# Two-layer graph attention: one exponential in natural rows, transposed blocks moved between quadrants by DMA, and a new order of the slot

### Which function is being tuned?

```python
qkv = (x @ Wqkv + bqkv).reshape(b, n, 3, h, dh)
qkv = jnp.transpose(qkv, (2, 0, 3, 1, 4))
q, k, v = (qkv[0], qkv[1], qkv[2])
mask = adj + jnp.eye(n, dtype=adj.dtype) > 0
scores = jnp.einsum('bhnd,bhmd->bhnm', q, k) * (1.0 / sqrt(dh))
scores = jnp.where(mask[None, None], scores, jnp.finfo(scores.dtype).min)
attn = jax.nn.softmax(scores, axis=-1)
y = jnp.einsum('bhnm,bhmd->bhnd', attn, v)
y = jnp.transpose(y, (0, 2, 1, 3)).reshape(b, n, e)
out = y @ Wproj + bproj
# per layer: x = layernorm(x + out)
```

### Which lines change?

The exponential runs on whole rows in one instruction, so that sums of rows need no exchange between halves. VectorE transposes 32 by 32 blocks into a new tile `t_p`, and eight DMAs of 64 KB each put the blocks into the quadrants where `ps_y` reads them. In TensorE's slot the values come first, then the transposition of the next x, then the query and key tiles; the scores always stand behind `ps_y`. VectorE keeps the next x (`xt_l`) at the end of the slot before, ahead of the statistics. The residual rows are loaded two slots ahead.

```diff
-        t_s = sb("t_s", [P, H * NODES])
+        t_p = sb("t_p", [P, HALVES, H, Q])
...
-        p_t = sb("p_t", [P, H, NODES])
+        p_t = sb("p_t", [P, HALVES, H, Q])
...
+        MOVES = 2 * HALVES * HALVES * LOADED
...
+            def shuffle():
+                for b in range(2):
+                    for nh in range(HALVES):
+                        for mh in range(HALVES):
+                            r_n, r_m = Q * (HALVES * b + nh), Q * (HALVES * b + mh)
+                            sp.dma_start(p_t[r_m:r_m + Q, nh, :, :], t_p[r_n:r_n + Q, mh, :, :]
+                                         ).then_inc(shuffled, LOADED)
...
                 if s.has(1):
-                    sp.wait_ge(out_ready, s.count(0) + Z_CREDIT)
+                    sp.wait_ge(t_ready, s.count(2))
                     sp.sem_inc(passed, 1)
...
+                    sp.wait_ge(pv_done, s.count(1))
+                    sp.sem_inc(passed, 1)
+                    shuffle()
...
-            def slot(s):
-                next_tiles(s, QKA[s.p])
-
-                if s.k == 0:
-                    pe.wait_ge(wv_low, 2 * s.layer + 2)
-                if not v_ahead(s, 0):
-                    values(s, 0)
-                next_tiles(s, QKM[s.p])
-
+            def next_x(s):
                 if s.has(AHEAD) and s.pair(AHEAD)[0] > 0:
...
                     transpose_x(s.k % 4)
 
-
-                late = bool(QKM[s.p])
-                if not late:
-                    next_scores(s)
+            def slot(s):
+                if s.k == 0:
+                    pe.wait_ge(wv_low, 2 * s.layer + 2)
+                if not v_ahead(s, 0):
+                    values(s, 0)
+                next_x(s)
+                next_tiles(s, QKA[s.p])
+                next_tiles(s, QKM[s.p])
                 pe.wait_ge(v_kept, s.count(1) + V_CREDIT)
-                pe.wait_ge(pt_ready, s.count(1))
+                pe.wait_ge(shuffled, s.count(1, MOVES))
...
                 last.then_inc(pv_done, 1)
-                if late:
-                    next_scores(s)
+                next_scores(s)
                 next_tiles(s, QKB[s.p])
...
+            def exp(b):
+                nc.scalar.activation(e_s[b][:], e_s[b][:], ACT.Exp, scale=SCALE).then_inc(exp_done, 1)
...
             def invert_sum(b, steps):
-
-                nc.vector.reduce_sum(red[:], e_s[b][:].rearrange("p (c m) -> p c m", m=Q), axis=AX.X).then_inc(dve_step, 1)
-                across_halves(steps)
+                nc.vector.reduce_sum(row_sum[:], rows_of(e_s[b]), axis=AX.X).then_inc(dve_step, 1)
+                dve.wait_ge(dve_step, steps)
                 nc.vector.reciprocal(row_inv[:], row_sum[:]).then_inc(inv_ready, 1)
 
             def transpose_p(b):
-                nc.vector.transpose(p_t[:], e_s[b][:].rearrange("p (h c) -> p h c", h=H)).then_inc(pt_ready, 1)
+                for mh in range(HALVES):
+                    last = nc.vector.transpose(t_p[:, mh, :, :], rows_of(e_s[b])[:, :, mh * Q:(mh + 1) * Q])
+                last.then_inc(t_ready, 1)
...
             def slot(s):
                 b = s.k % 2
...
+                if s.has(1):
                     dve.wait_ge(exp_done, s.count(2))
-                    invert_sum(1 - b, steps)
+                    invert_sum(1 - b, s.count(2, SOFTMAX_STEPS))
                 dve.wait_ge(yh_kept, s.count(1))
                 nc.vector.tensor_tensor(by_graph(y_l), y_of(ps_y), by_graph(y_h).bitcast(FP32),
                                         ALU.subtract).then_inc(yl_kept, 1)
                 if s.has(2):
                     dve.wait_ge(s_done, s.count(3))
-                    add_mask()
-                    subtract_max(s.count(3), steps + 3)
+                    add_mask(b)
+                    find_max(b, s.count(3))
+                if s.has(1):
+                    dve.wait_ge(normed, s.count(2))
+                    dve.wait_ge(shuffled, s.count(1, MOVES))
+                    transpose_p(1 - b)
+                if s.has(2):
+                    subtract_max(b, s.count(2, SOFTMAX_STEPS) + 1)
...
                 nc.vector.tensor_tensor(x_res[b][:], ps_zt[:], x_res[b][:], ALU.add).then_inc(z_ready, 1)
+                if s.has(1) and not v_ahead(s, 1):
+                    keep_v(s, 1)
+                if s.has(AHEAD + 1):
+                    keep_next_xl(s, 1)
                 dve.wait_ge(z_ready, s.count(1) + Z_CREDIT)
                 nc.vector.bn_stats(stats[:], x_res[b][:]).then_inc(var_ready, 1)
```

More of the change, by code:

```diff
@@ L122, in gnn_kernel @@
         z_out = [sb(f"z_out{b}", [P, E]) for b in range(2)]
-        red = sb("red", [P, H * HALVES])
-        red_x = sb("red_x", [P, H * HALVES])
         row_max = sb("row_max", [P, H])
-        row_sum = sb("row_sum", [P, H * HALVES])
-        row_inv = sb("row_inv", [P, H * HALVES])
+        row_sum = sb("row_sum", [P, H])
+        row_inv = sb("row_inv", [P, H])
         stats = sb("stats", [P, 6])
@@ L171, in gnn_kernel @@
         normed = sem("normed")
-        pt_ready = sem("pt_ready")
+        t_ready = sem("t_ready")
+        shuffled = sem("shuffled")
         yh_kept = sem("yh_kept")
@@ L183, in gnn_kernel @@
         V_CREDIT = YL_CREDIT = Z_CREDIT = 1
-        SOFTMAX_STEPS = 4
+        SOFTMAX_STEPS = 2
+        MOVES = 2 * HALVES * HALVES * LOADED
         POOL_STEPS = 3
@@ L312, in _ @@
                 sp.dma_start(b_p[:, layer, :], weights[layer][3].unsqueeze(0).to_broadcast([P, E])).then_inc(bias_in, LOADED)
-            sp.dma_start(x_res[0][:], sources[0][0:P, :]).then_inc(res_loaded[0], LOADED)
+            for m in range(2):
+                sp.dma_start(x_res[m][:], sources[0][m * P:(m + 1) * P, :]).then_inc(res_loaded[m], LOADED)
             sp.dma_start(idn[:], ident).then_inc(ident_in, LOADED)
@@ L323, in _ @@
                 load_x(0, m * P, m % 4)
+            def shuffle():
[5 more added lines that the diff above has]
+                                         ).then_inc(shuffled, LOADED)
+            sp.wait_ge(t_ready, 1)
+            shuffle()
             def slot(s):
@@ L352, in slot @@
                 if s.has(1):
-                    sp.wait_ge(out_ready, s.count(0) + Z_CREDIT)
+                    sp.wait_ge(t_ready, s.count(2))
                     sp.sem_inc(passed, 1)
[L355 to L360, removed]
+                    sp.wait_ge(pv_done, s.count(1))
+                    sp.sem_inc(passed, 1)
+                    shuffle()
+                if switch and s.k == UNROLL - 1:
+                    sp.wait_ge(wv_low, 2 * s.layer + 3)
+                    load_w(s.layer + 1, P1)
                 sp.wait_ge(out_ready, s.count(1) + Z_CREDIT)
@@ L365, in slot @@
                              ).then_inc(stored[s.k % 2], LOADED)
[L367 to L371, removed]
+                if s.has(2):
+                    layer, row = s.pair(2)
+                    if layer > 0:
+                        sp.wait_ge(stored[s.k % 2], s.ring(2 - PAIRS, 2, 1))
+                        sp.sem_inc(passed, 1)
+                    sp.dma_start(x_res[s.k % 2][:], sources[layer][bass.ds(row, P), :]
+                                 ).then_inc(res_loaded[s.k % 2], LOADED)
+            run_slots(sp, slot, loops=LOOPS - 1)
             for b in range(2):
@@ L495, in slot @@
                                                     v_s[s.k % 2][rows, DH * h:DH * h + DH],
-                                                    p_t[rows, place(g, hh), :],
+                                                    p_t[rows, :, place(g, hh), :],
                                                     start=True, stop=True)
                 last.then_inc(pv_done, 1)
-                if late:
-                    next_scores(s)
+                next_scores(s)
                 next_tiles(s, QKB[s.p])
@@ L604, in slot @@
                 switch = s.fixed and s.j == LOOPS and s.layer + 1 < LAYERS
+                if s.has(AHEAD):
+                    keep_next_xh(s)
+                if switch and s.k == UNROLL - 1:
+                    act.wait_ge(v_done, PAIRS * (s.layer + 1))
+                    split_w(s.layer + 1, V0)
+                    split_w(s.layer + 1, V1)
                 keep_tiles(s, QKA[s.p])
@@ L611, in slot @@
                     split_w(s.layer + 1, K1)
[L612 to L617, removed]
                 act.wait_ge(pv_done, s.count(1))
@@ L627, in slot @@
                     act.wait_ge(shifted, s.count(3))
-                    exp(s.k % 2, (0,))
-                    exp(s.k % 2, (1,))
+                    exp(s.k % 2)
             run_slots(act, slot, between=split_w_proj)
@@ L634, in _ @@
         def _(dve):
[L635 to L644, removed]
@@ L646, in add_mask, with rows_of @@
-            def add_mask():
-                nc.vector.tensor_tensor(t_s[:].rearrange("p (h c) -> p h c", h=H),
-                                        ps_s[:].rearrange("p (h c) -> p h c", h=H),
+            def rows_of(e):
+                return e[:].rearrange("p (h c) -> p h c", h=H)
```

(51 more changed lines are left out.)

### What does the profiler show before the change?

How to read it: one execution, slowest core, us unless ns; L and a number is a source line. 1 busy time by engine, 2 the same in 40 slices (tenths; PEclk the granted TensorE clock), 3 DMA queues, 4 the chain that set the end, 5 groups by cost and what they waited for, 6 DMA issues and landing times.

```text
span 1945.4 us, 55526 instructions
## 1 busy us (share of the span) xinstructions
PE 1786.8 (92%) x22784; PEld 1418.1 (73%) x22784; DVE 1382.8 (71%) x2196; ACT 1072.0 (55%) x1681; POOL 663.3 (34%) x784
## 2 busy tenths in 40 slices
PE   6889989999899998999898999999999999999996
PEld 5677777777777777777676777777777777777774
DVE  3677776777767677777776767777767777767676
ACT  4555555555456555555655555555565655655643
POOL 2233333333333333332544333333333333333334
PEclk9899999999999999999999999999999999999998
DMA  5011111111111111122221111111111111121111
GB/s 181 26 58 51 50 60 57 50 51 56 60 51 50 52 65 50 50 66 83 72 72 61 50 53 64 51 60 56 51 57 61 50 66 51 50 67 51 45 40 44
DMA packets 67072, 113.80 MB, mean 58 GB/s; under 512 B 8864, under 2 KB 17184, under 8 KB 66848
## 3 DMA queue, kind: packets, MB, share of 16 engines
q1 hardware_dynamic: 66848, 110.27, 17.3%
HBM read 76.69 MB, written 33.55 MB: 57 GB/s over the span
## 4 chain that ended last, share of the span: by engine, by line
PE 59%; DVE 19%; ACT 14%; issue 6%; DMA 1%; SPq 1%; POOL 0%; POOLq 0%; ACTq 0%; DVEq 0%
PE ps_qk L380 11%; ACT e_s L544 11%; PE ps_qk L381 10%; PE ps_qk L382 10%; PE ps_zt L380 4%; PE ps_zt L382 4%; PE ps_zt L381 4%; PE ps_v L382 4%; PE ps_v L381 4%; PE ps_v L380 4%; DVE row_max L656 3%; DVE t_s L658 3%; DVE t_s L647 3%; DVE xt_l L672 3%; ACT xt_h L532 3%
## 5 line engine op out<-in xcount | busy, mean ns | idle before, releaser
L544 ACT ACTIVATE e_s<-t_s 32x512 f32<-32x512 f32 x1024 | 644.0, 629 | 351.1 <-DVE t_s L658 340.7
L380 PE MATMUL ps_qk<-xt_h,wqk_l 128*128 128x512 f32 x1024 | 430.9, 421 | 78.1 <-DVE xt_l L672 70.6
L381 PE MATMUL ps_qk<-xt_l,wqk_h 128*128 128x512 f32 x1024 | 418.6, 409 | 0.0
L382 PE MATMUL ps_qk<-xt_h,wqk_h 128*128 128x512 f32 x1024 | 418.1, 408 | 0.0
L774 POOL TENSOR_TENSOR e_s<-e_s,row_inv 128x1024 f32<-128x1024 f32 x128 | 245.3, 1916 | 402.7 <-DVE row_inv L665 402.7
L524 ACT ACTIVATE k_x<-ps_qk,b_kx,half 128x512 f32<-128x512 f32 x256 | 185.2, 775 | 256.6 <-PE ps_qk L382 254.4
L380 PEld LDWEIGHTS ps_qk<-xt_h,wqk_l 128*128 128x128 f32 x1024 | 201.5, 197 | 132.2 <-issue 68.3
L813 POOL TENSOR_SCALAR var_eps<-mean_var 128x1 f32<-128x1 f32 x128 | 29.6, 231 | 783.7 <-DVE mean_var L766 783.7
L730 DVE TENSOR_TENSOR v_s<-ps_v,b_v 128x512 f32<-128x512 f32 x128 | 87.5, 684 | 272.3 <-PE ps_v L382 272.3
L380 PE MATMUL ps_zt<-wp_h,y_l 128*128 128x512 f32 x512 | 218.5, 427 | 61.3 <-DVE y_l L747 52.2
L382 PEld LDWEIGHTS ps_qk<-xt_h,wqk_h 128*128 128x128 f32 x1024 | 201.6, 197 | 50.2
(11 more groups left out here) (48 smaller groups left out, 2459.8 us busy)
## 6 DMA issues: line engine op xcount, KB each, us to landing
x_in<-x_t SPq DMA_DIRECT2D x64, 256.0 KB, 3.3
x_res<-x SPq DMA_DIRECT2D x64, 256.0 KB, 2.9
hidden<-z_out SPq DMA_DIRECT2D x64, 256.0 KB, 2.1
x_in<-hidden SPq DMA_DIRECT2D x64, 256.0 KB, 2.8
x_res<-hidden SPq DMA_DIRECT2D x64, 256.0 KB, 2.9
out<-z_out SPq DMA_DIRECT2D x64, 256.0 KB, 2.1
w_stage<-wqkv SPq DMA_DIRECT2D x12, 512.0 KB, 5.8
w_stage<-wproj SPq DMA_DIRECT2D x4, 512.0 KB, 5.0
```

What stands on the lines that cost most here:

```text
L380: nc.tensor.matmul(ps, lhs_l(t), rhs_h(t), start=(t == 0), stop=False)
L381: nc.tensor.matmul(ps, lhs_h(t), rhs_l(t), start=False, stop=False)
L382: last = nc.tensor.matmul(ps, lhs_h(t), rhs_h(t), start=False, stop=(t == KT - 1))
L544: last = nc.scalar.activation(e[r_m:r_m + Q, :, nh, :], t[r_n:r_n + Q, :, mh, :], ACT.Exp, scale=SCALE)
```

### How fast was the old version?

| what | value |
|---|---|
| median of 3 runs | 1944.53 us (1944.43 to 1947.05) |
| profiled execution, its own time | 1947.16 us |
| span of the profiled execution | 1945.4 us, mean granted clock 0.965 |
| TensorE matmul busy | 1786.8 us (92%) |
| VectorE busy | 1382.8 us (71%) |
| ScalarE busy | 1072.0 us (55%) |
| GpSimd busy | 663.3 us (34%) |
| TensorE busy from 400 to 600 us (first layer) | 184.83 of 200 us, granted clock 0.95 |
| TensorE busy from 1300 to 1500 us (second layer) | 189.08 of 200 us, granted clock 0.99 |
| store of a 256 KB tile, issue to landing, median | 2.1 us |

### Did it help?

Slower: a run takes 3.2% more time than it did.

The changed kernel takes 2007.64 us (2005.6 to 2010.03, 4 runs) against 1944.48 us (1942.06 to 1947.05, 4 runs) of the kernel before on the same chip: ratio 1.0323, 95% interval 1.0308 to 1.0337. It is slower by 63 us.

What follows compares the result with a forecast made beforehand. TensorE, busy for 92% of the span, was taken to bound the kernel, so only its waits could be won: 1945 - 100 + 88 = about 1933 us, 8 times in 10 between 1893 and 1988.

Steps and rivals of the forecast that it cites:

- That the moves add a latency chain: From the end of ps_y through scores, mask, maximum, transposition, eight issues and landing: near 10 us until the next ps_y.
- it shows in the slot without a tile ahead of ps_y: In every fourth slot, without query or key block ahead of ps_y, only 7 us of TensorE work cover the 10.
- Eight issues of at least 0.33 us: On one queue, the eight DMAs that move the transposed blocks were put at no less than 0.33 us each.
- a wait of 2.5 to 3 us: New wait of TensorE before ps_y in every fourth slot; in 32 slots 80 to 95 us.
- About 100 us can be won: TensorE's waits for xt_l (70.6 us, nearly all removed) and y_l (52.2 us, perhaps 30 us removed) shrink.
- the order with x first: Taking x first in the slot removes nearly all of the 70.6 us in 31 waits for the low part of x.
- the exponential's saving on ScalarE is no time: One instruction for eight saves some 4 us of ScalarE a slot, but the engine has slack, so no time is won.
- the 30 us of y_l: Tiles behind the scores and a ScalarE free sooner remove perhaps 30 us of the projection's 52.2 us wait.
- Start and tail, "some 5 us": At the kernel's start and tail no blocks hide the moves, which adds some 5 us.
- The way to the other side: If the moves' issues take 0.6 us each, the new wait is about 5 us, 160 us in all; time near 1995 us.
- 88 us for the moves: The term added in the sum for the latency the moves bring: 1945 - 100 + 88.

### Why was the prediction wrong?

The forecast was 1933 us, faster; the kernel takes 2007.6 us. **The main cause is the time that SyncE's queue needs to issue eight DMAs**, the "moves" that put the transposed probabilities into the quadrants where the product with them, ps_y, reads them. Eight issues took 4.96 us. They hold ps_y in every fourth slot, the one of four in which no query or key tile stands ahead of it, and TensorE's clock falls behind that wait. With the moves left out and all else kept, the kernel took 1819.95 us, 187.7 us less; with half of them issued by a second queue, 1888.0 us; with the same bytes in two DMAs, which leaves out the change of quadrant, 1841.5 us.

1. *That the moves add a latency chain, and that it shows in the slot without a tile ahead of ps_y: right.* Almost all of the moves' cost is there: without them the 31 fourth slots up to slot 123 take 437.8 instead of 602.7 us, while the other slots up to there change by less than 2 us.

2. *"Eight issues of at least 0.33 us", and from them a wait of 2.5 to 3 us: the term that was sized wrong.* One issue in the row of moves took 590 ns (median), and eight took 4.96 us, where the sum had 2.6 us. The 0.33 us came from a load that stood alone between other work. Two things part it from the moves. Loads of the same kind that follow each other take longer: in the kernel before, four of them at the start took 1.91 us, 0.48 us each (start and duration first).

```profile
1.38 1.91 SPq L280 DMA_DIRECT2D x_in<-x_t  x4
```

And the moves, from tile to tile, are another kind of transfer: even the first of the eight, which follows no other issue closely, took 524 ns (median). So ps_y of a fourth slot starts 3.5 us later than without moves, not 2.5 to 3 us. The Trainium skill, "DMA: Bandwidth & Descriptors", section "Issuing engines are not separate DMA queues", says that issuing from several engines saves only the time to initiate, which is usually small beside the transfer. The first half agrees with this case: the landing stayed at 2.0 to 2.1 us with two queues. The second does not: eight initiations took 4.96 us against that landing, and a second queue saved 119.6 us.

3. *That the new wait would cost only its own length: the step that was missing.* The prediction put the clock behind the wait at nothing. In one fourth slot after the change TensorE stood for 4.44 us, then the granted clock was 0.50 through ps_y and the scores, and the scores took 2.03 us instead of 1.16 us. Over the 31 fourth slots 109.5 us of the moves' cost come by the later start of ps_y and 55.4 us behind it, where TensorE is hardly idle with or without the moves and only the clock differs. With two queues the clock fell in 8 of the 31 fourth slots, and they took 119.0 us less together. Two neighbouring ones of that run waited alike, 2.10 and 2.12 us; from ps_y's start to the end of the projection the one with the lower clock took 11.93 us, the one with the clock at 1.00 took 10.34 us. The Trainium skill, "TensorE: Matmul & The Clock Gate", section "Why this matters for your kernels", warns of idle gaps between bursts of matmuls because the clock falls; the trace agrees, with 0.50 behind the 4.44 us. The kernel before paid this too: in its first layer the wait for xt_l, the low part of x, in a fourth slot is followed by a granted clock of 0.50 (its trace by stretches: length, busy us and count of PE, PEld, DVE, ACT, POOL; granted clock; DMA share; GB/s):

```profile
646.50:649.20 2.70, 0.01 (x1) 0.02 (x1) 1.29 (x2) 1.82 (x4) 2.00 (x2) 0.88 0.29 103
649.20:653.00 3.80, 3.80 (x9) 3.02 (x10) 3.66 (x9) 0.00 (x0) 1.36 (x1) 0.50 0.43 138
```

4. *"About 100 us can be won": near in size, wrong in its reason.* Without the moves the rest of the change wins 126 us, and the waits for xt_l and y_l are 10.7 and 9.5 us instead of 70.6 and 52.2 us. But the prediction credited the order with x first for the wait for xt_l, and held that the exponential's saving on ScalarE is no time because that engine has slack; a ScalarE that is free sooner had only a part in the 30 us of y_l. With the new order kept, the moves left out and the exponential cut into eight instructions again, the kernel took 1971.3 us, and the wait for xt_l was back at 80.5 us in 31 waits. So the short exponential won the time: xt_h, the high part of x, stands behind it on ScalarE, and xt_l and the next tiles hang on xt_h. The kernel before shows the same chain in the fourth slot above (start, duration, engine, line; in brackets the idle time before and its releaser):

```profile
642.12 5.11 ACT L544 ACTIVATE e_s<-t_s 32x512 f32<-32x512 f32 x8 [5.52 <-DVE t_s L658]
...
647.25 0.62 ACT L532 CAST xt_h<-x_in 128x512 fp32r<-128x512 f32 x1
...
647.91 1.15 DVE L672 TENSOR_TENSOR xt_l<-x_in,xt_h 128x512 fp32r<-128x512 f32 x1 [2.45 <-ACT xt_h L532]
...
649.19 0.79 PE L380 MATMUL ps_qk<-xt_h,wqk_l 128*128 128x512 f32 x1 [2.73 <-DVE xt_l L672]
```

The new order with the long exponential was no faster than the kernel before, even without moves. No run has the short exponential in the old order, so what the new order adds to it is not shown.

5. *Start and tail, "some 5 us": too small.* The moves cost 8.5 us up to the end of slot 0 and 10.9 us in the last four slots.

6. *The way to the other side, issues of 0.6 us and 1995 us: its issues were the ones that came.* Its wait was put at 5 us, 160 us in all. By the prediction's own terms that gives 1945 - 100 + 160 = 2005 us and not 1995 us. Measured, the fourth slots lost 165 us to the moves, but two thirds by the wait and a third by the clock, which this way did not have either. That the two totals lie so near is luck.

The forecast had 88 us for the moves, and they cost 187.7 us. Of the difference about 55 us are the clock that it left out, 27 us the wait that it sized too short, and 14 us the start and the tail. The rest of the change won 26 us more than forecast, for another reason than the one given, and hid a part of this.

Put together, 1945 us, less 126 us for the rest of the change, plus 165 us in the fourth slots and 21 us elsewhere for the moves, is 2005 us. These terms were read from the same runs, so this sum only shows that none is left out.

### What carries over to other kernels?

Price a row of DMAs by issues of the same kind that follow each other, not by one that stands alone, and ask for the fewest and largest, or issue them from a second queue, when a chain waits for the last. An engine with slack over the span can still hold the critical chain: look at what stands behind its long instruction in its own order. When a change puts a wait on TensorE, look at the granted clock behind the wait as well as at the wait.

### What did the runs show of the hardware?

- An issue's time followed the number of DMAs, not their bytes: 590 ns (median) for 64 KB from 32 rows, 508 ns for 256 KB from 128 rows, both from tile to tile. Their landing, 2.0 and 2.4 us, differed by 0.4 us for four times the bytes.
- Two queues issued side by side at nearly the pace of one: four issues took 2.46 us on ScalarE's queue and 2.61 us on SyncE's at the same time.
- An exponential of 32x512 took 629 ns and one of 128x1024 took 1060 ns: eight times the data, twice the elements in a row, 1.7 times the time. With the exponential cut into eight, the moves left out in both, ScalarE was busy for 1017.9 instead of 574.0 us.
- In the slots shown, 4.4 and 2.7 us of idle TensorE were followed by a clock of 0.50. Waits of 2.1 us, with two queues, were followed by the lower clock in some fourth slots and not in others.
